# Down products of the experts from split precision to fp32, and query, key and value products from fp32 to split precision

### What is the reference?

```python
x = x + attn(LN(x))          # 16 heads of 16, causal softmax, then out @ Wo + bo
x = x + ffn(LN(x))

# attn
Q, K, V = x @ Wq + bq, x @ Wk + bk, x @ Wv + bv
h = layernorm(x @ dp_w1 + dp_b1) * ln_g + ln_b
drift = gelu(h) @ dp_w2 + dp_b2
gate = tanh(gelu(drift * g_w1 + g_b1) @ g_w2 + g_b2)      # one number for each key
out = (softmax(Q K^T * scale) * gate) @ V

# ffn: each token goes to 2 of 8 experts (F = 128), and all go to a shared one of width 256
y = sum over the chosen e of weight_e * ((silu(x @ w1_e.T) * (x @ w3_e.T)) @ w2_e.T)
shared = (silu(x @ shared_gate_w.T) * (x @ shared_up_w.T)) @ shared_down_w.T
```

### What does the change do?

The down products of the expert layer become one fp32 matmul each, instead of three in split precision. `w2` is loaded straight into place as fp32 (two of the six chunks of expert weights are no longer split), the hidden values are copied once by ScalarE, and VectorE's subtraction for their low part is gone. The products for queries, keys and values go from one fp32 matmul to three in split precision: ScalarE's copy of the transposed x gives the high part, a new subtraction on VectorE the low part, and the weights are split once at the start, out of a raw copy that borrows the memory of `xnb`. The planner's durations follow, and a branch for a transposed form of the expert units, which no unit used, is removed.

```diff
-FFN_CHUNKS = 6
+FFN_CHUNKS, SPLIT_CHUNKS = 6, 4
...
+                add("ACT", ("WA", h), (800, 1200)[h], due, [("WL", h)])
+                add("DVE", ("WB", h), (960, 1380)[h], due, [("WA", h)])
...
-                add("ACT", ("AC", n, t), 380, due, [("AT", n, t)], frees=(("AT", n, t), None))
+                add("ACT", ("AC", n, t), 380, due, [("AT", n, t)])
+                add("DVE", ("AL", n, t), 420, due, [("AC", n, t)], frees=(("AT", n, t), None))
...
-                    add("PE", ("AQ", n, c, v), 1800, due_q,
-                        [("WL", 1)] + [("AC", n, t) for t in range(c * QPC, (c + 1) * QPC)] + before, 1, FULL)
+                    add("PE", ("AQ", n, c, v), 1380, due_q,
+                        [("WB", 1)] + [("AL", n, t) for t in range(c * QPC, (c + 1) * QPC)] + before, 1, FULL)
...
-                    add("PE", ("AV", n, t), 1380, due_v, [("WL", 0), ("AC", n, t), ("VA", n - 1, GROUPS - 1)], 1, FULL)
+                    add("PE", ("AV", n, t), 1060, due_v, [("WB", 0), ("AL", n, t), ("VA", n - 1, GROUPS - 1)], 1, FULL)
...
-            add("DVE", ("HL", n, q, u), 420, due + 2000, [("HH", n, q, u)], frees=(("HT", n, q, u), None))
-        add("PE", ("ED", n, q, u), 700, due + 2500, [("HL", n, q, u)], int(q == QS or u == 0), FULL)
+        add("ACT", ("HH", n, q, u), 390, due + 2000, [("HT", n, q, u)] + free, frees=(("HT", n, q, u), None))
+        add("PE", ("ED", n, q, u), 900, due + 2500, [("HH", n, q, u)], int(q == QS or u == 0), FULL)
...
-                [("WP", FFN_CHUNKS - 1)] if n == 0 else []))
+                [("WP", SPLIT_CHUNKS - 1)] if n == 0 else []))
...
-            add("ACT", ("WH", i), 1300, begin + 6000, [("WF", i), ("WC",)])
-            add("POOL", ("WP", i), 2900, begin + 8000, [("WH", i)])
+        if i < SPLIT_CHUNKS:
+            add("ACT", ("WH", i), 1300, begin + 6000, [("WF", i), ("WC",)])
+            add("POOL", ("WP", i), 2900, begin + 8000, [("WH", i)])
...
+            def low_xt(item, n, t):
+                tt = t % QPC
+                dve.wait_ge(a_hi, n * TILES + t + 1)
+                nc.vector.tensor_tensor(xt_lo[:, :, tt * P:(tt + 1) * P], bank(("AT", n, t))[:, 0:KE * P].rearrange(
+                    "p (k s) -> p k s", k=KE), xt_hi[:, :, tt * P:(tt + 1) * P], ALU.subtract).then_inc(freed[release[item][0]], 1)
...
-                    last = mm(bank(item)[:, 0:E + DP], xt[:, k, tt * P:(tt + 1) * P], wvd[:, k, :],
-                              start=(k == 0), stop=(k == KE - 1))
+                    for i, (x, w) in enumerate(((xt_hi, wvd_hi), (xt_hi, wvd_lo), (xt_lo, wvd_hi))):
+                        last = mm(bank(item)[:, 0:E + DP], x[:, k, tt * P:(tt + 1) * P], w[:, k, :],
+                                  start=(k == 0 and i == 0), stop=(k == KE - 1 and i == 2))
...
-                    last = mm(bank(item), w[:, k, m * P:(m + 1) * P], xt[:, k, :], start=(k == 0), stop=(k == KE - 1))
+                    for i, (w, x) in enumerate(((hi, xt_hi), (hi, xt_lo), (lo, xt_hi))):
+                        last = mm(bank(item), w[:, k, m * P:(m + 1) * P], x[:, k, :],
+                                  start=(k == 0 and i == 0), stop=(k == KE - 1 and i == 2))
...
-                    for j, (h, w) in enumerate(((h_hi, w2_hi), (h_hi, w2_lo), (h_lo, w2_hi))):
-                        last = mm(bank(first)[:, t * E:(t + 1) * E], h[:, z % 2, i * P:(i + 1) * P], w[:, cs],
-                                  start=(item == first and i == 0 and j == 0),
-                                  stop=(j == 2 and (q == QS or (u == quarter_units(n) - 1 if UPRIGHT[z] else u >= quarter_units(n) - QT and i == 1))), skip_group_check=True)
+                    last = mm(bank(first)[:, t * E:(t + 1) * E], h_t[:, z % 2, i * P:(i + 1) * P], w2[:, cs],
+                              start=(item == first and i == 0), stop=(q == QS or u >= quarter_units(n) - QT and i == 1), skip_group_check=True)
```

More of the change, by code:

```diff
@@ L147 @@
 UNIT_NO = {unit: z for z, unit in enumerate(UNITS)}
-UPRIGHT = [False for _ in UNITS]
 def look_of(n, q, u=0):
@@ L415, in expert @@
         free = [("ED",) + two] if z > 1 else []
-        add("PE", ("EU", n, q, u), 1490 if q == QS or UPRIGHT[z] else 1350, due, ready + [("ET",) + two], 1, FULL)
-        add("ACT", ("ET", n, q, u), 390, due + 700, [("EU", n, q, u)] + ([("HL" if UPRIGHT[z - 2] else "HT",) + two] if z > 1 else []))
+        add("PE", ("EU", n, q, u), 1490 if q == QS else 1350, due, ready + [("ET",) + two], 1, FULL)
+        add("ACT", ("ET", n, q, u), 390, due + 700, [("EU", n, q, u)] + ([("HT",) + two] if z > 1 else []))
         add("DVE", ("EP", n, q, u), 420, due + 1000, [("ET", n, q, u)])
@@ L468, in quarter @@
         for i in range(quarter_units(n)):
-            expert(n, q, i, begin + i * 3000, low + [("WP", FFN_CHUNKS - 1)])
+            expert(n, q, i, begin + i * 3000, low + [("WP", SPLIT_CHUNKS - 1), ("WF", FFN_CHUNKS - 1)])
         add("DVE", ("FD", n, q), 690, begin + 9000, [("ED", n, q, quarter_units(n) - 1)], frees=(("ED", n, q, 0), None))
@@ L592, in build @@
         r_s = dram("r_s", (B * S, E))
-        wq = sb("wq", [P, KE, E])
-        wk = sb("wk", [P, KE, E])
-        wvd = sb("wvd", [P, KE, E + DP])
+        wq_hi, wq_lo, wk_hi, wk_lo = (sb(name, [P, KE, E], F32R) for name in ("wq_hi", "wq_lo", "wk_hi", "wk_lo"))
+        wvd_hi, wvd_lo = (sb(name, [P, KE, E + DP], F32R) for name in ("wvd_hi", "wvd_lo"))
         wo = sb("wo", [P, KE, E])
@@ L599, in build @@
         w13_lo = sb("w13_lo", [P, KE, BLOCKS * 2 * F], F32R)
-        w2_hi = sb("w2_hi", [P, BLOCKS * E], F32R)
-        w2_lo = sb("w2_lo", [P, BLOCKS * E], F32R)
+        w2 = sb("w2", [P, BLOCKS * E])
         logits_t = sb("logits_t", [P, Q])
@@ L628, in build @@
         xn = sb("xn", [P, 2, E])
-        xt = sb("xt", [P, KE, CHUNK])
+        xt_hi, xt_lo = (sb(name, [P, KE, CHUNK], F32R) for name in ("xt_hi", "xt_lo"))
         st_a = sb("st_a", [P, TILES, 6])
@@ L662, in build @@
         x2l = sb("x2l", [P, 2, KE, Q], F32R)
+        raw = xnb[:].rearrange("p t e -> p (t e)")[:, 0:KE * (3 * E + DP)].rearrange("p (k n) -> p k n", k=KE)
+        wvd_raw, wq_raw, wk_raw = raw[:, :, 0:E + DP], raw[:, :, E + DP:2 * E + DP], raw[:, :, 2 * E + DP:]
         st_c = sb("st_c", [P, QT, 6])
@@ L690, in build @@
         act_t = sb("act_t", [P, 2, Q])
-        h_hi = sb("h_hi", [P, 2, Q], F32R)
-        h_lo = sb("h_lo", [P, 2, Q], F32R)
+        h_t = sb("h_t", [P, 2, Q])
         xs = sb("xs", [P, 2, QT, E])
@@ L701, in build @@
         wv_in, wqk_in, wc_in = sem("wv_in"), sem("wqk_in"), sem("wc_in")
-        wf_in, wf_hi, wf_lo = sem("wf_in"), sem("wf_hi"), sem("wf_lo")
+        wf_in, wf_hi, wf_lo, wd_in = sem("wf_in"), sem("wf_hi"), sem("wf_lo"), sem("wd_in")
         gw_split, const_set, ones_set = sem("gw_split"), sem("const_set"), sem("ones_set")
@@ L705, in build @@
         a_stat, a_aggr, a_var, a_rstd, a_xn = (sem(n) for n in ("a_stat", "a_aggr", "a_var", "a_rstd", "a_xn"))
+        wa_split, wb_split = ([sem(f"{name}{k}") for k in range(2)] for name in ("wa_split", "wb_split"))
+        a_hi = sem("a_hi")
         at_full, av_full, aq_full = sem("at_full"), sem("av_full"), sem("aq_full")
@@ L722, in build @@
         ct_full, c_hi, cg_full, cg_tanh, cj_full, route, px_full = (sem(n) for n in ("ct_full", "c_hi", "cg_full", "cg_tanh", "cj_full", "route", "px_full"))
-        eu_full, e_tanh, e_gate, ht_full, h_high, h_split, ed_full = (
-            sem(n) for n in ("eu_full", "e_tanh", "e_gate", "ht_full", "h_high", "h_split", "ed_full"))
+        eu_full, e_tanh, e_gate, ht_full, ed_full = (
+            sem(n) for n in ("eu_full", "e_tanh", "e_gate", "ht_full", "ed_full"))
         r_st, xs_ld, y_ld, r_ld, out_st = ([sem(f"{n}{i}") for i in range(2)] for n in ("r_st", "xs_ld", "y_ld", "r_ld", "out_st"))
@@ L751, in routed @@
             return before + r + (r < ROUTE[n].index("place"))
[L753 to L759, removed]
         def gates_ups(n, q, u):
[L763 to L766, removed]
+            both = bank(("EU", n, q, u)).rearrange("p (t c) -> p t c", t=QT)
             return both[:, :, 0:F], both[:, :, F:]
@@ L812, in build, with up_halves, down_half @@
         wf_raw = xnb[:].rearrange("p t e -> p (t e)")[:, 0:BLOCKS * F]
[L814 to L820, removed]
+        def up_halves(i):
+            w, k = divmod(i, KE)
+            return tuple(x[:, k, :].rearrange("p (b w f) -> p b w f", w=2, f=F)[:, :, w, :] for x in (w13_hi, w13_lo))
+        def down_half(i):
+            return w2[:, (i - SPLIT_CHUNKS) * BLOCKS // 2 * E:(i - SPLIT_CHUNKS + 1) * BLOCKS // 2 * E]
         @block.sync
@@ L850, in load_weights @@
                 if k == 0:
-                    sp.dma_start(wvd[:, :, 0:E], ins["Wv"].rearrange("(k p) n -> p k n", p=P)).then_inc(wv_in, 16)
-                    sp.dma_start(wvd[:, :, E:], ins["dp_w1"].rearrange("(k p) n -> p k n", p=P)).then_inc(wv_in, 16)
```

(79 more changed lines are left out.)

30 lines of the change are left out of this document (6 added, 24 removed).

### Where does the old version spend its time?

How to read it: one execution, slowest core, us unless ns; L and a number is a source line. 1 busy time by engine, 2 the same in 40 slices (tenths; PEclk the granted TensorE clock), 3 DMA queues, 4 the chain that set the end, 5 groups by cost and what they waited for, 6 DMA issues and landing times.

```text
span 1861.7 us, 36373 instructions
## 1 busy us (share of the span) xinstructions
PE 1687.5 (91%) x12802; PEld 1001.4 (54%) x12802; DVE 1289.8 (69%) x2528; ACT 1081.0 (58%) x1808; POOL 769.8 (41%) x1126
## 2 busy tenths in 40 slices
PE   7898889888988999999998889998998889998899
PEld 3444345434544566555554456555664557665677
DVE  4767667867696678777687657766678557873566
ACT  3567645665565555765557656575557665667432
POOL 4424512543235221632238751352207772167740
PEclk9699899999998999999999889999999989999899
DMA  5566644643345433644445754534425763346430
GB/s 155 156 191 190 187 138 139 190 128 99 99 134 161 112 101 105 181 111 132 137 127 168 202 160 121 175 106 116 143 85 160 218 177 115 103 147 202 134 100 12
DMA packets 192721, 261.36 MB, mean 140 GB/s; under 512 B 19616, under 2 KB 127264, under 8 KB 192544
## 3 DMA queue, kind: packets, MB, share of 16 engines
q1 hardware_dynamic: 181792, 229.67, 42.4%
q0 software_dynamic: 10752, 29.37, 5.5%
HBM read 130.98 MB, written 127.40 MB: 139 GB/s over the span
## 4 chain that ended last, share of the span: by engine, by line
PE 49%; DMA 11%; DVE 11%; POOL 9%; issue 8%; ACT 8%; SPq 3%; POOLq 0%; ACTq 0%; DVEq 0%
PE ps_all L1994 10%; PE ps_all L1884 8%; DVE mx L1476 6%; PE ps_all L2025 5%; PE ps_all L1864 5%; PE ps_all L1832 5%; ACT probs L1294 5%; PE ps_all L1816 4%; PE ps_all L1802 3%; PE ps_all L1893 3%; DMA qk_s<-ql 3%; POOL yab L1159 2%; DMA yab<-ys_s,slot_u 2%; POOL xs_s L1148 2%; POOL probs L1118 1%
## 5 line engine op out<-in xcount | busy, mean ns | idle before, releaser
L1476 DVE TENSOR_REDUCE mx<-ps_all 128x2 f32<-128x1024 f32 (+2 forms) x640 | 617.4, 1004 | 130.4 <-PE ps_all L1832 76.1
L1294 ACT ACTIVATE probs<-ps_all 128x1024 f32<-128x1024 f32 x576 | 569.6, 1026 | 221.2 <-PE ps_all L1864 219.1
L1832 PE MATMUL ps_all<-k_st,q_st 63*128 63x512 f32 (+3 forms) x1536 | 300.7, 422 | 53.7 <-ACT probs L1294 26.7
L1884 PE MATMUL ps_all<-probs,vaug 128*32 128x512 f32 (+3 forms) x3072 | 318.8, 512 | 31.8 <-POOL probs L1118 28.3
L1118 POOL TENSOR_SCALAR_AFFINE_SELECT probs<-probs 128x512 f32<-128x512 f32 x256 | 160.9, 643 | 421.8 <-ACT probs L1294 420.9
L1864 PE MATMUL ps_all<-q_st,k_st 64*128 64x512 f32 (+3 forms) x1536 | 264.4, 404 | 25.8 <-ACT probs L1294 14.4
L1832 PEld LDWEIGHTS ps_all<-k_st,q_st 63*128 63x128 f32 x1536 | 151.8, 194 | 171.9 <-ACT probs L1294 58.9
L1864 PEld LDWEIGHTS ps_all<-q_st,k_st 64*128 64x128 f32 x1536 | 131.6, 194 | 158.9 <-issue 80.2
L1728 DVE SCALAR_TENSOR_TENSOR act_t<-act_t,ps_all 128x256 f32<-128x256 f32 x168 | 70.0, 418 | 165.5 <-ACT act_t L1357 165.3
L1994 PE MATMUL ps_all<-w_hi,x2h 128*128 128x512 f32 (+1 forms) x480 | 170.2, 355 | 9.5 <-issue 4.4
L1994 PE MATMUL ps_all<-w_lo,x2h 128*128 128x512 f32 (+1 forms) x480 | 159.4, 332 | 0.0
(11 more groups left out here) (195 smaller groups left out, 2933.4 us busy)
## 6 DMA issues: line engine op xcount, KB each, us to landing
qk_s<-qh SPq DMA_DIRECT2D x116, 256.0 KB
q_st<-qk_s SPq DMA_DIRECT2D x128, 192.0 KB, 3.6
k_st<-qk_s SPq DMA_DIRECT2D x128, 192.0 KB, 4.5
xs<-xs_s SPq DMA_DIRECT2D x72, 256.0 KB, 4.4
ys_s<-ysb SPq DMA_DIRECT2D x72, 256.0 KB
o_s<-o_sb SPq DMA_DIRECT2D x64, 256.0 KB
qk_s<-ql SPq DMA_DIRECT2D x57, 256.0 KB
xs_s<-ysb SPq DMA_DIRECT2D x20, 512.0 KB, 6.7
```

What stands on the lines that cost most here:

```text
L1294: nc.scalar.activation(to, of, ACT.Exp, scale=DH ** -0.5).then_inc(freed[release[item][0]], 1)
L1476: last = nc.vector.tensor_reduce(to[:, :, p, qt % QPC], both[:, :, at:at + keys], X_AXIS, ALU.max)
L1832: last = mm(bank(item, j)[:, to:to + keys], q_st[r, q_half(n, g, c), p, qt % QPC * P:(qt % QPC + 1) * P], k_st[r, k_half(n, g, kc), p, 0:k ...
L1884: last = mm(bank(first)[32 * h:32 * h + 32, q0 - c * CHUNK:], vaug[:, kt, g, h * VW:h * VW + 32], probs[:, s % 2, h, at:at + cols], start= ...
```

### What were the times without the change?

| Engine | busy us | share of the span | instructions |
|---|---|---|---|
| TensorE matmul (PE) | 1687.5 | 91% | 12802 |
| TensorE weight load (PEld) | 1001.4 | 54% | 12802 |
| VectorE (DVE) | 1289.8 | 69% | 2528 |
| ScalarE (ACT) | 1081.0 | 58% | 1808 |
| GpSimd (POOL) | 769.8 | 41% | 1126 |

### Faster or slower?

The edit cost 1.1% of the run time.

The changed kernel takes 1881.91 us, the median of ten runs (1870.71 to 1889.75), against 1861.66 us before in ten runs beside it (1858.14 to 1866.29). The ratio is 1.0109, with a 95% interval of 1.0084 to 1.0133: slower by 1.1%, where 1842 us was forecast.

A forecast was written before the change was run, and what follows sets the result against it. TensorE was taken as the bound: 30 and 22 us saved, 30 us added, so 22 us lighter; with a few us from VectorE against costs at the start and end, 1842 us was forecast, range 1822 to 1861 us.

The forecast's parts named there:

- planning anew: Order of all engines, replanned from the new durations: can move waits by some 10 us either way.
- The sum of the matmuls: TensorE: queries and keys save 30 us, values save 22 us, down products add 30 us; 22 us lighter in all.
- The start: Kernel start: the attention weights are split there, some 3 us in which TensorE may wait.
- The step more that the low part of x puts ahead of each projection: Ahead of each query, key and value product: one more hop stands in the way, given no size.
- The last stretch: Last 120 us, with 40 down products and no projection: grow by about 7 us.
- fewer split weights would let the experts begin earlier: Expert weights: two of six split chunks fall away, so the first batch's second half can begin earlier; no size.
- The strongest way to the other side: Projections' gain lost in waits; longer down products, starting splits and last stretch stay on the path: 1872 us; slower: chance 0.09.
- VectorE's relief: VectorE loses 70 us of subtractions and gains 27 us; of these 43 us only a few come through.

The follow-up runs named there:

- the crossed kernels: Two kernels, items swapped after planning: the changed work in the old kernel's order (1869.58 us), and the old work in the changed kernel's order (1906.58 us).

### Why was the prediction wrong?

**The main cause is the order that the planner makes from the new durations, not the new instructions.** The same changed work took 1869.6 us in the order of the old kernel and 1881.9 us in its own order, 12.3 us, which is most of the measured loss (1881.9 against 1861.7 us, 20.2 us; the ratios to the kernel before are 1.0038 and 1.0109). The prediction said that planning anew "can move waits by some 10 us either way". This is the step that failed: it was sized at 10 us without any row behind it and left out of the sum, and all six kernels with a newly planned order came out 17 to 50 us slower than the kernel before by their medians, among them the old kernel with nothing but three assumed durations altered (1915.3 us) and the two that made one half of the change alone (1904.9 us with the down products, 1882.0 us with queries, keys and values).

**What an order costs depends on the work in it.** The old work took 1863.9 us in its own order and 1906.6 us in the new one, 42.7 us more and not 12.3. In part that is the old work's own subtraction ahead of each down product, put afterwards into an order that was planned without it: the down products wait 23.0 us for it instead of 3.7. Read the other way, the new work saves 24.7 us in the new order and costs 5.7 us in the old one. That these 24.7 us lie near the 22 us of the forecast is luck, as the old work stood in an order that wasn't made for it. By either way round the order is the term that costs most. The old order is the best of all that were tried, for either work. Why it is so good is open; one explanation that no run tests is that the due times written into the planner, which the change leaves as they are, fit the old durations.

**The miss of 40 us has more in it than the order.** Forecast were 1842 us, measured 1881.9. The order has 12.3 us of the difference. The sum of the matmuls, below, has some 10 us: 22 us less were forecast and 12.3 us came. Most of the rest, by estimate, is what the new work paid elsewhere even in the old order, where TensorE was 12.3 us less busy in the trace and the kernel 5.7 us slower by the medians: 18 us, at the start, in waits, and in what the fastest execution, which is the one traced, doesn't show.

**The order costs in two ways.** For the same work, between the old and the new order, the profiled executions differ by 21.3 us of span. That is more than the 12.3 us of the medians, since the one in the old order is the fastest of its ten. TensorE's busy time grew by 18.1 us (1675.2 to 1693.3 us). 7.1 us of that are filler matmuls that the kernel issues where its plan has TensorE idle (152 of 45.1 us against 168 of 52.2 us), so they stand for waiting and not for work; with the 3.2 us of new time outside TensorE's busy time, waiting has 10.3 us. The rest fits the clock: at means of 0.959 and 0.953, TensorE was at half speed, 1.2 GHz, for 152.6 and 176.9 us, twice the missing share of the span, and half of the 24.3 us between them is 12.2 us, the most that can be lost. By the traces' records of the clock, TensorE was busy at half speed for 132.4 and 153.1 us, which makes 10.4 us of loss. The twelve executions of the changed kernel point the same way: 1870.71 us at a clock of 0.959, 1889.75 us at 0.947, with the others between. In the old order the same work has a median clock of 0.958, in the new one 0.952. The Trainium skill, in "TensorE: Matmul & The Clock Gate", section "HAM oscillation — how this bites in real kernels", describes waits that let the clock fall and counts the loss as half of the time at the lower clock; the 10.4 us, counted so, agree with what fillers leave of the 18.1 us, 11.0 us. That the waits of the new order are what lowered its clock is argued and not isolated by a run. The prediction had no term for the clock at all.

**The sum of the matmuls had the right signs and about half the size.** Forecast: 30 us saved on queries and keys, 22 us on values, 30 us added by the down products, 22 us less in all. In the trace of the new work in the old order, the distances from each matmul's start to the next, with waits taken out, give 14.1 us saved (116.1 to 102.0), 11.1 us saved (88.6 to 77.5) and 12.4 us added (142.9 to 155.3): 12.8 us less, and the page has 12.3 us less busy time. Each price was right inside a stream (six split matmuls of 512 columns 0.23 us apart, a down product in fp32 0.86 us), but the forecast multiplied undisturbed distances by counts. The first and the last matmul of a group stand further apart from their neighbours: over all query and key groups of the changed kernel the median distances are 0.335, 0.232, 0.232, 0.230, 0.232 and 0.318 us, 1.58 us and not 1.38. The four records of an fp32 group before sum to 1.82 us in the same way, near the 1.85 us of the forecast, so a group saves 0.24 us where 0.47 us was forecast. A down product, 168 of them, took 0.85 us and then 0.92 us on the mean, 0.07 us more where 0.18 us was forecast, as the six split ones had cost more than their 0.70 us. The Trainium skill, in "FP8 and Floating Point Precision", section "TensorE Precision Notes", has an fp32 product as four passes; two records of 0.43 us against one of 0.23 us, a ratio of 3.7, agree.

**The start was sized rightly for the new order.** The prediction had "some 3 us in which TensorE may wait" for the splitting of the weights. In the new order the first transpose comes at 8.75 us against 7.41 us and the first value product at 12.05 us against 8.62 us, 1.3 and 3.4 us later. With the new items put into the old order the first transpose comes at 13.27 us, 5.9 us later, because VectorE's means for the first norm stand behind the splitting there. In the old order the time outside TensorE's busy time grew by 11.0 us (174.2 to 185.2 us) and took back most of the 12.3 us saved: 5.9 us of it is the start, and 5.1 us are other waits. The step more that the low part of x puts ahead of each projection was named without a price; waits that this subtraction ended are 13.0 us in the old order and 1.6 us in the new one, in part in place of other waits. All of this is read from the trace and not isolated by a run of its own.

**The other small terms.** The last stretch was to grow by 7 us. From the start of the last of the attention's sums to the end it takes 132.3 us before (from 1729.4 us), 130.8 us with the new work in the old order (from 1729.6), and 136.1 us in the changed kernel (from 1745.6): the longer down products alone don't lengthen it. That fewer split weights would let the experts begin earlier doesn't show either: their first up product starts at 252.1 us before and at 256.6 us after. The strongest way to the other side, 1872 us, was made of the projections, the down products, the start and the last stretch, and had nothing of the order.

**VectorE's relief was rightly given little, and its size was overrated.** It was forecast to be 43 us lighter and became 23.0 us lighter: the subtractions gone had 69.3 us and the new ones of x 25.3 us, and the prices were right, but VectorE's records overlap in time, so the engine's busy time falls by less than they add up to (all its records together are 37.7 us less, 1423.1 to 1385.4). Nothing shows that any of it came through. The Trainium skill, in "Perfetto Trace Analysis", section "Identifying the Most-Contended Engine", says that the share in which matmuls are busy is no good measure of how near TensorE is to its limit. No run here measures that limit, but the busy time alone did mislead: with the new work in the old order TensorE was busy for 12.3 us less, and the kernel was 5.7 us slower by the medians.

**Planning with truer durations didn't help.** With the changed kernel's own measured durations in the planner (1670, 1235 and 985 ns for 1380, 1060 and 900) it took 1883.0 us. What stays open is which item's place costs most: the order was only exchanged as a whole.

### What carries over to other kernels?

Where a planner fixes the order of all engines from assumed durations, a changed duration is a change of its own: measure it alone, by altering only the number, before the new instructions are judged, and judge these once in the old order. A saving of 1% on the busiest engine can be smaller than what such orders differ by (12 to 50 us here, 0.7 to 2.7%). And a forecast for a nearly full TensorE needs a term for the granted clock: between the two orders of the same work, waiting grew by some 10 us and half speed took some 10 us more, though no run shows which brought the other.

### What was not expected of the hardware?

The changed kernel's time follows its granted clock closely from one execution to the next: over twelve executions a mean clock lower by 0.012 (0.959 to 0.947) goes with 19 us more. By estimate that is 2 x 0.012 of 1880 us more at half speed, 45 us, of which half, 23 us, is lost at most. The kernel before is tied to it more loosely (1854.85 us at 0.961 beside 1860.68 us at 0.965). It varies from 1854.85 to 1873.47 us in the thirteen executions beside the crossed kernels, so a difference under 0.5% needs many of them.
